# Products of the second pass in blocks of 512 columns, with the odd 32 columns of each tile multiplied apart

## What was changed

The products of tiles 1 to 15 take blocks of 512 columns: three banks hold columns 0 to 1535 of a tile. The last 32 columns of the 15 tiles are gathered in one array of 480 columns by a further VectorE instruction per tile (a second comparison of those columns) and multiplied once per hidden block, in the fourth bank, ahead of that block's product of the last tile. ScalarE copies this bank to one of two small buffers, VectorE takes its statistics, and one DMA per hidden block stores it in 15 places of h_spill, 32 columns (128 bytes) of each partition in each. Stores of the other products end at column 1536; loads of the third pass are as before, and wait for the new stores too. Tile 0 is as before. The second number of BUSY, the unread products after the first sum over partitions, goes from 8 to 4.

```diff
--- before.py
+++ after.py
@@ -40,6 +40,18 @@
+BANK = 512
+BLOCKS = TN // BANK
+TRIM = BLOCKS * BANK
+LEFT = TN - TRIM
+LEFTS = (G - 1) * LEFT
+SETS = T + (G - 1) * BLOCKS + 1
+EARLY_SETS = T + (EARLY - 1) * BLOCKS
+EARLY_COLUMNS = TN + (EARLY - 1) * TRIM
 def pair_of(s):
@@ -53,7 +65,7 @@
-BUSY = (12, 8, 12, 10)
+BUSY = (12, 4, 12, 10)
 PIECES = T * FIRST
@@ -107,7 +119,7 @@
         h_stats = mem[:, o:o + HC * G * T * 6].rearrange("p (m s v) -> p m s v", m=HC, v=6)
-        h_triplets = h_stats.rearrange("p m s (e v) -> p m (s e) v", v=3)
+        h_triplets = h_stats.rearrange("p m s (e v) -> p m (s e) v", v=3)[:, :, 0:2 * SETS, :]
         o += HC * G * T * 6
@@ -119,6 +131,10 @@
         lif2_state = sb("lif2_state", [P, 2, 2 * PN], F32)
+        left_mem = sb("left_mem", [P, KC * LEFTS // 4 + 2 * LEFTS], F32)
+        spikes1_left = left_mem[:, 0:KC * LEFTS // 4].bitcast(F8).rearrange("p (k n) -> p k n", k=KC)
+        left_stage = left_mem[:, KC * LEFTS // 4:].rearrange("p (r n) -> p r n", r=2)
         resid = mem[:, SP2:SP2 + RESIDS * KC * TN].rearrange("p (r u k n) -> p r u k n", r=RESIDS, u=T * PAIR, k=KC)
@@ -142,6 +158,8 @@
         halves = psum[:, :, :].rearrange("p (f t) n -> p f t n", f=2)[:, :, :, 0:PN]
+        banks = [psum[:, 4 * f:4 * f + BLOCKS, :] for f in range(2)]
+        left_bank = [psum[:, 4 * f + 3, 0:LEFTS] for f in range(2)]
         by_sample = psum[:, :, :].rearrange("p (f t) (b n) -> p f (t b) n", f=2, b=PAIR)[:, :, :, 0:N]
@@ -179,6 +197,10 @@
         h_counted = sem("h_counted")
+        left_done = sem("left_done")
+        left_read = sem("left_read")
+        left_counted = sem("left_counted")
+        left_stored = [sem(f"left_stored{r}") for r in range(2)]
         early_part = sem("early_part")
@@ -248,7 +270,13 @@
                     sp.wait_ge(g1_read, j + 1 - FIRST)
-                sp.dma_start(h_spill[s, m, :, :], stage[:, j % STAGES, :]).then_inc(h_stored[j % STAGES], 16)
+                cols = TN if s == 0 else TRIM
+                sp.dma_start(h_spill[s, m, :, 0:cols], stage[:, j % STAGES, 0:cols]).then_inc(h_stored[j % STAGES], 16)
+            def store_left(m):
+                sp.wait_ge(left_read, m + 1)
+                sp.dma_start(h_spill[1:G, m, :, TRIM:TN].rearrange("s p n -> p s n"),
+                             left_stage[:, m % 2, :].rearrange("p (s n) -> p s n", n=LEFT)).then_inc(left_stored[m % 2], 16)
@@ -257,6 +285,8 @@
                     sp.wait_ge(h_stored[j % STAGES], 16 * (j // STAGES + 1))
+                    if n > 0:
+                        sp.wait_ge(left_stored[m % 2], 16 * (m // 2 + 1))
                 if u < UNITS:
@@ -288,6 +318,9 @@
             for i in range(END_JOBS):
+                s, m = JOBS[LAST * HC + i]
+                if s == G - 1:
+                    store_left(m)
                 store_hidden(LAST * HC + i)
@@ -295,6 +328,8 @@
                 sp.wait_ge(h_stored[r], 16 * len(JOBS) // STAGES)
+            for r in range(2):
+                sp.wait_ge(left_stored[r], 16 * HC // 2)
             load_hidden(UNITS + 4)
@@ -379,8 +414,18 @@
                     act.wait_ge(h_stored[j % STAGES], 16 * (j // STAGES))
-                act.activation(stage[:, j % STAGES, :].rearrange("p (t n) -> p t n", t=T), halves[:, j % 2, :, :], ACT.Copy
-                               ).then_inc(g1_read, 1)
+                if JOBS[j][0] == 0:
+                    here, there = halves[:, j % 2, :, :], stage[:, j % STAGES, :].rearrange("p (t n) -> p t n", t=T)
+                else:
+                    here, there = banks[j % 2], stage[:, j % STAGES, 0:TRIM].rearrange("p (i n) -> p i n", n=BANK)
+                act.activation(there, here, ACT.Copy).then_inc(g1_read, 1)
+            def keep_left(m):
+                act.wait_ge(left_done, m + 1)
+                if m >= 2:
+                    act.wait_ge(left_counted, m - 1)
+                    act.wait_ge(left_stored[m % 2], 16 * (m // 2))
+                act.activation(left_stage[:, m % 2, :], left_bank[m % 2], ACT.Copy).then_inc(left_read, 1)
@@ -448,6 +493,9 @@
             for i in range(END_JOBS):
+                s, m = JOBS[LAST * HC + i]
+                if s == G - 1:
+                    keep_left(m)
                 keep_hidden(LAST * HC + i)
@@ -629,6 +677,8 @@
                 dve.wait_ge(lif1_step, (s + 1) * LIF1_OPS)
+                dve.tensor_scalar(spikes1_left[:, :, (s - 1) * LEFT:s * LEFT],
+                                  x_ring[:, s % XRING, T - 1, PAIR - 1, :, N - LEFT:N], 1.0, None, ALU.is_ge, saturate=False)
                 dve.tensor_scalar(spikes1[:, s % SPIKE_RING, :, :].rearrange("p k (u n) -> p u k n", n=N),
@@ -637,11 +687,20 @@
                     dve.wait_ge(g1_read, j + 1 - FIRST)
-                for t in range(T):
-                    if j < FIRST:
-                        dve.wait_ge(first_read, t * FIRST + j + 1)
-                    ins = dve.bn_stats(h_stats[:, m, s * T + t, :], stage[:, j % STAGES, t * PN:(t + 1) * PN])
+                if s == 0:
+                    for t in range(T):
+                        if j < FIRST:
+                            dve.wait_ge(first_read, t * FIRST + j + 1)
+                        ins = dve.bn_stats(h_stats[:, m, t, :], stage[:, j % STAGES, t * PN:(t + 1) * PN])
+                else:
+                    for i in range(BLOCKS):
+                        ins = dve.bn_stats(h_stats[:, m, T + (s - 1) * BLOCKS + i, :],
+                                           stage[:, j % STAGES, i * BANK:(i + 1) * BANK])
                 ins.then_inc(h_counted, 1)
+            def count_left(m):
+                dve.wait_ge(left_read, m + 1)
+                dve.bn_stats(h_stats[:, m, SETS - 1, :], left_stage[:, m % 2, :]).then_inc(left_counted, 1)
@@ -669,11 +728,11 @@
-                late = h_triplets[:, m, 8 * EARLY - 1, :]
-                link(dve.bn_aggr(h_moments[:, m, :], h_triplets[:, m, 0:8 * EARLY, :].rearrange("p s v -> p (s v)")))
-                dve.memset(late[:, 0:1], float(EARLY * TN)).then_inc(early_part, 1)
+                late = h_triplets[:, m, 2 * EARLY_SETS - 1, :]
+                link(dve.bn_aggr(h_moments[:, m, :], h_triplets[:, m, 0:2 * EARLY_SETS, :].rearrange("p s v -> p (s v)")))
+                dve.memset(late[:, 0:1], float(EARLY_COLUMNS)).then_inc(early_part, 1)
                 dve.tensor_copy(late[:, 1:2], h_moments[:, m, 0:1]).then_inc(early_part, 1)
-                dve.tensor_scalar(late[:, 2:3], h_moments[:, m, 1:2], float(EARLY * TN), None, ALU.mult
+                dve.tensor_scalar(late[:, 2:3], h_moments[:, m, 1:2], float(EARLY_COLUMNS), None, ALU.mult
                                   ).then_inc(early_part, 1)
@@ -747,7 +806,7 @@
                 for m in range(2 * q, 2 * q + 2):
-                    link(dve.bn_aggr(h_moments[:, m, :], h_triplets[:, m, 8 * EARLY - 1:, :].rearrange("p s v -> p (s v)")))
+                    link(dve.bn_aggr(h_moments[:, m, :], h_triplets[:, m, 2 * EARLY_SETS - 1:, :].rearrange("p s v -> p (s v)")))
                 link(dve.tensor_tensor(t2[:, at], h_moments[:, at, 1], inv_squared[:, at], ALU.mult))
@@ -765,6 +824,9 @@
             for i in range(END_JOBS):
+                s, m = JOBS[LAST * HC + i]
+                if s == G - 1:
+                    count_left(m)
                 count_hidden(LAST * HC + i)
@@ -776,6 +838,7 @@
                     dve.wait_ge(early_part, 3 * HC)
+                    dve.wait_ge(left_counted, 2 * FINAL.index(i) + 2)
                     moments(FINAL.index(i))
@@ -888,21 +951,37 @@
                 ins.then_inc(first_done, 1)
+            def left_product(m):
+                if m >= 2:
+                    pe.wait_ge(left_read, m - 1)
+                n = 0
+                for w in (w1_hi, w1_lo):
+                    for k in range(KC):
+                        ins = pe.matmul(left_bank[m % 2], w[:, k, m * P:(m + 1) * P], spikes1_left[:, k, :],
+                                        start=(n == 0), stop=(n == 2 * KC - 1))
+                        n += 1
+                ins.then_inc(left_done, 1)
             for j, (s, m) in enumerate(JOBS):
                     pe.wait_ge(spikes1_ready, s + 1)
+                if s == G - 1:
+                    left_product(m)
                 if j < FIRST + 2:
                     pe.wait_ge(g1_read, j - 1 - FIRST)
+                here = halves[:, j % 2, :, :] if s == 0 else banks[j % 2]
+                size = PN if s == 0 else BANK
                 n = 0
                     for k in range(KC):
-                        for t in range(T):
-                            ins = pe.matmul(halves[:, j % 2, t, :], w[:, k, m * P:(m + 1) * P],
-                                            spikes1[:, s % SPIKE_RING, k, t * PN:(t + 1) * PN],
+                        for i in range(T if s == 0 else BLOCKS):
+                            ins = pe.matmul(here[:, i, :], w[:, k, m * P:(m + 1) * P],
```

(1 more changed line is left out.)

## What the kernel has to compute

```python
T, B, C, H, N = 4, 32, 384, 1536, 196
def lif(x_seq):                       # scan over the 4 time steps
    def step(v, x):
        v = v + (x - v) / TAU
        s = spike_fn(v - V_TH)        # 1.0 where v >= V_TH
        return (v * (1.0 - s), s)
...
h = batchnorm(group_norm(x), fc2_gamma, fc2_beta)
h = lif(h)
h = jnp.einsum('tbcn,hc->tbhn', h, fc1_w) + fc1_b[None, None, :, None]
h = batchnorm(h, fc1_gamma, fc1_beta)   # mean and variance over t, b and n
h = lif(h)
out = x + jnp.einsum('tbhn,ch->tbcn', h, fc2_w) + fc2_b[None, None, :, None]
```

## The kernel as it stood

| what | number |
|---|---|
| median of 3 runs | 1670.61 us (1669.63 to 1671.38) |
| profiled execution | 1669.08 us, its span 1667.2 us |
| busy PE, VectorE, ScalarE | 1560.5, 1376.6, 826.5 us |
| L904, second pass's products, 128x392 | 4512 from 141.2 to 894.3 us |
| L643, statistics of 392 columns | 768, 555 ns each |
| L382, copy from PSUM, 1568 columns | 188, 1476 ns each |
| stores to h_spill | 192 of 784 KB, 3.9 us to landing (median) |
| the same, 800 to 850 us | 12, 3.5 / 6.6 / 10.3 us (least, median, most) |
| DMA queue q10 (small packets) | 9840 packets, 2.36 MB, 1.0% of 16 engines' span |
| chain of waits, share of the span | PE 85%, VectorE 7%, L923 44%, L904 40% |

### Profiler output for the unedited kernel

One profiled execution on the slowest core, in us unless ns is written; L12 is line 12 of the kernel. 1 busy time (PEld: TensorE's weight loads), 2 busy tenths in 40 slices (PEclk: granted clock), 3 DMA queues, 4 the chain that ended last, 5 costly groups with the idle time before them and its releaser, 6 DMA issues.

```text
span 1667.2 us, 23037 instructions
## 1 busy us (share of the span) xinstructions
PE 1560.5 (94%) x9306; PEld 905.0 (54%) x9306; DVE 1376.6 (83%) x2041; ACT 826.5 (50%) x712; POOL 102.9 (6%) x80
## 2 busy tenths in 40 slices
PE   0139999999999999999999999999999999999999
PEld 0115555555555555555555555555555555555555
DVE  6988867667777787897998999988888998888881
ACT  2307566665555555564554754554455445545530
POOL 0200000000000000000000110111111001111110
PEclk9669999999999999999999999999999999999999
DMA  9955876877556666455997599999999999999965
GB/s 366 395 221 232 294 285 255 281 274 269 230 238 269 252 263 259 199 207 216 339 320 266 195 335 336 337 284 286 287 298 308 316 336 294 287 280 289 302 218 152
DMA packets 132058, 461.39 MB, mean 277 GB/s; under 512 B 18928, under 2 KB 21744, under 8 KB 131952
## 3 DMA queue, kind: packets, MB, share of 16 engines
q1 hardware_dynamic: 105792, 421.43, 65.8%
q0 software_dynamic: 16320, 36.13, 12.1%
q10 hardware_dynamic: 9840, 2.36, 1.0%
HBM read 264.85 MB, written 192.68 MB: 274 GB/s over the span
## 4 chain that ended last, share of the span: by engine, by line
PE 85%; DVE 7%; SPq 3%; DMA 2%; ACT 1%; issue 1%; DVEq 0%; ACTq 0%
PE psum L923 44%; PE psum L904 40%; DVE mem L643 3%; SPq L221 3%; DMA x_mem<-in_x 2%; DVE spikes_mem L518 1%; PE psum L887 1%; ACT x_mem L389 1%; DVE lif_state L727 1%; DVE x_mem L730 1%; DVE spikes_mem L742 1%; SPq L226 0%; DVE h_moments L750 0%; PE psum L862 0%; PE psum L869 0%
## 5 line engine op out<-in xcount | busy, mean ns | idle before, releaser
L904 PE MATMUL psum<-mem 128*128 128x392 fp8e4 x4512 | 752.6, 328 | 0.6 <-ACT mem L382 0.6
L904 PEld LDWEIGHTS psum<-mem 128*128 128x128 f16 x4512 | 436.4, 97 | 316.7 <-issue 1.0
L643 DVE BATCH_NORM_STATS2 mem<-mem 128x6 f32<-128x392 f32 x768 | 377.5, 555 | 155.7 <-ACT mem L382 150.8
L382 ACT ACTIVATE mem<-psum 128x1568 f32<-128x1568 f32 x188 | 277.5, 1476 | 317.0 <-PE psum L904 314.8
L389 ACT ACTIVATE x_mem<-x_mem,affine 128x1568 f32<-128x1568 f32 x192 | 310.5, 1684 | 66.7 <-DMA x_mem<-h_spill 51.8
L727 DVE SCALAR_TENSOR_TENSOR lif_state<-x_mem 128x784 f32<-128x784 f32 x288 | 270.0, 973 | 67.5 <-ACT x_mem L389 67.2
L730 DVE SCALAR_TENSOR_TENSOR x_mem<-lif_state,x_mem 128x784 f32<-128x784 f32 x288 | 268.4, 973 | 0.6
L923 PE MATMUL psum<-mem,w_hi 128*128 128x392 fp8e4 x1152 | 244.3, 328 | 0.0
L923 PE MATMUL psum<-mem,w_lo 128*128 128x392 fp8e4 x1152 | 244.2, 328 | 0.0
L923 PE MATMUL psum<-spikes_mem,w_hi 128*128 128x392 fp8e4 x1152 | 238.5, 328 | 0.9 <-ACT mem L468 0.8
L923 PE MATMUL psum<-spikes_mem,w_lo 128*128 128x392 fp8e4 x1152 | 238.4, 328 | 0.0
(11 more groups left out here) (98 smaller groups left out, 320.2 us busy)
## 6 DMA issues: line engine op xcount, KB each, us to landing
h_spill<-mem SPq DMA_DIRECT2D x192, 784.0 KB, 3.9
x_mem<-h_spill SPq DMA_DIRECT2D x96, 1568.0 KB, 12.0
x_mem<-in_x SPq DMA_DIRECT2D x111, 588.0 KB, 11.7
mem<-in_x POOLq DMA_DIRECT2D x60, 588.0 KB, 11.8
out<-mem SPq DMA_DIRECT2D x60, 588.0 KB, 8.3
mem<-in_x SPq DMA_DIRECT2D x4, 588.0 KB, 13.1
mem<-in_L_conv_fc_w SPq DMA_DIRECT2D x4, 576.0 KB, 13.5
spikes_mem<-in_L_conv_fc_w SPq DMA_DIRECT2D x3, 768.0 KB, 5.7
```

The costliest lines, as they stand in the source:

```text
L382: act.activation(stage[:, j % STAGES, :].rearrange("p (t n) -> p t n", t=T), halves[:, j % 2, :, :], ACT.Copy).then_inc(g1_read, 1)
L643: ins = dve.bn_stats(h_stats[:, m, s * T + t, :], stage[:, j % STAGES, t * PN:(t + 1) * PN])
L904: ins = pe.matmul(halves[:, j % 2, t, :], w[:, k, m * P:(m + 1) * P], spikes1[:, s % SPIKE_RING, k, t * PN:(t + 1) * PN], start=(n == 0), ...
```

## Measured

The edit saved 0.55% of the run time.

The kernel takes 1660.42 us after the change, the median of 6 runs, against 1670.14 us for the kernel before in 6 runs beside them: a ratio of 0.9945, with a 95% interval of 0.9935 to 0.9955, or 9.7 us less. The profiled executions are 1669.08 us before and 1660.71 us after, their spans 1667.2 and 1658.9 us: 8.3 us are to be found in the two traces.

What follows compares the result with a forecast made beforehand. The prediction took PE to bound the second pass: 1670.6 us, less 3.4 for fewer products and 1.0 for fewer unread products, plus 0.4 for stalls, gave 1666.6 us, range 1663 to 1675.

Steps and rivals of the forecast that it cites:

- The direction: Whole kernel: faster by over 0.2% chance 0.52, within 0.2% 0.26, slower by over 0.2% 0.22.
- fewer products: Second pass: 1008 fewer products at 3.33 ns each take 3.4 us off, all on the path.
- fewer unread products: Prologue, second sum on PE: four unread products instead of eight end in time, about 1.0 us off the chain.
- one price of 3.33 ns per product, the same for all: Second pass: each product of 392 columns takes 166.67 ns, 3.33 ns beyond its columns' 163.33 ns at 2.4 GHz.
- twelve unread products of 512 columns: Test of the fixed price: one every 216.5 ns, 3.2 ns beyond 213.33, taken to confirm a price per product.
- some 11 us longer: Stage of the new stores: new products lengthen it by about 11 us, helping DMA absorb most of the stores.
- 0.4 us of new stalls: Stage of the new stores, DMA already 92 to 93% busy: stalls add 0.4 us to the sum.
- The new stores: 12 stores of 1920 pieces of 128 bytes, each some 3.2 us of all 16 engines; most expected to be absorbed.
- the 27 ns taken over from another queue's packets: DMA: queue q10's packets took about 27 ns, used to price a new store at some 3.2 us.

## Looking back

### Why the prediction was wrong

The direction was right and the size was not: 4.0 us were forecast, and 9.7 us came. The main cause of the gain is that the products of the second pass cost less beyond their columns: 752.2 us of them became 745.9, 6.3 us of the 8.3 us that the two profiles differ by. Two prices make this up, the number of products and the place in memory where their columns begin, and the prediction knew only the first. The direction was partly luck: of the two terms that carried it, fewer products are worth 2.5 us and fewer unread products 0.2 us at most, while 3.8 us of place and 2.0 us of vanished waits were not in the sum.

In every experiment named here the second weight is also copied instead of transposed; the second pass of the kernel before takes 752.84 us with the copy and 752.86 without.

- **The step that failed: one price of 3.33 ns per product, the same for all.** It was the mean excess of products of 392 columns over their columns at 2.4 GHz, and it mixes two things. With products of 256 columns, all beginning at multiples of 16 bytes, one followed another after 109.15 ns, and with products of 392 so placed after 165.83 ns: 2.5 ns beyond the columns each time, as for 480 and 512 columns (202.5 and 215.85 ns). That is the price of a product. The rest is the place: with the time steps moved to multiples of 16 bytes and the number of products kept, the mean went from 166.72 to 165.83 ns, 0.89 ns per product, and the kernel from 1669.3 to 1665.7 us.
- **The sum with both.** Number: 1008 fewer products x 2.5 ns = 2.5 us, less than the 3.4 us forecast. Place: the 4320 products that were replaced no longer carry 0.89 ns each, 3.8 us, of which the prediction had nothing. Together 6.3 us, as the traces have it. When the blocks of 512 were moved off by 8 bytes, 4.7 us came back, with the number unchanged; when each was made as two of 256, well placed, 8.1 us came back.
- **Where it could have been seen.** The prediction tested its fixed price on twelve unread products of 512 columns, found 216.5 ns, 3.2 ns beyond 213.33, and called that agreement. By their starts in the trace of before, the first of the eleven steps took 223 ns and the other ten 215.7 on average, 2.4 ns beyond the columns: one long step, hidden in the mean, made 2.4 look like 3.2. The alternation of 165.0 and 168.45 ns stood in the same trace, hidden in the mean of 166.7. The Trainium skill, page "TensorE: Matmul & The Clock Gate", section "Wait — 56ns, not 53.3ns?", gives a fixed cost of about 2.5 ns per matmul at the full clock (215.7 ns for 512 columns); the runs here agree for well-placed operands, and the 166.67 ns of the kernel before, 0.8 ns above that rule, was the sign that something else was in it.
- **Waits of PE in the last tiles: a gain of 2.0 us that the sum had at nothing.** The prediction saw that the stage of the last three tiles becomes some 11 us longer, but used it only as room for DMA, and put down 0.4 us of new stalls. Before, PE started three products 0.77, 0.20 and 0.99 us late: the first and the last waited until ScalarE had emptied PSUM, the second for spikes from VectorE. VectorE was busy 96% of the time from 834 to 894 us, and at the first of these waits ScalarE stood 3.9 us before its own work because VectorE had not its factors ready. With 7.5 us of unread products put into the last tile of the kernel before, all three waits vanished and the kernel lost 5.0 us, not 7.5. With the products of before made faster by their place alone, the waits grew to 3.3 us instead. So multiplying the last 32 columns of all tiles in the last tile also put 14.6 us of PE's work where VectorE and ScalarE were behind. That the fewer statistics of the change played no part is not shown.
- **The new stores: right that they are absorbed, with too high a price.** In the trace of the changed kernel a piece of 128 bytes took 13.0 ns on its DMA engine, against the 27 ns taken over from another queue's packets; a store of 1920 pieces is 1.6 us of 16 engines and not 3.2. PE waited for none.
- **Four unread products fewer: 1.0 us forecast, 0.2 us at most found.** The prediction took it that the sums over partitions in the prologue stood 1.0 us behind eight products that only keep PE busy. In the profile of the changed kernel, with four, these sums did begin 0.85 us earlier, but PE ran them at a granted clock of 1.2 GHz, half of full, and they took 1.54 us instead of 0.80: from the last statistics of x to the first product of the second pass 14.52 us instead of 14.75. With four unread products in the kernel before, it took 1669.15 against 1669.29 us, within the interval. The step took a wait seen in one execution for one that all have: with eight put back into the changed kernel, the same products ran at 2.4 GHz, took 1.90 us instead of 3.19 and delayed nothing.

Not settled: the two profiled executions differ by 8.4 us and the medians by 9.7. The interval of the medians, 7.5 to 10.9 us, takes in both. The kernel before varies from run to run (1668.06 to 1671.83 us in 15 runs), and its profiled execution was 1.1 us under the median of the runs beside the changed kernel. With four unread products its runs lay within 1.6 us and the changed kernel's within 0.5, which points to the prologue's clock, but that was not isolated.

### What to carry to other kernels

Look at the times from one start to the next by position in the inner loop, not at their mean: a mean excess per instruction can be two prices, and a change of block size alters both. Where operands of one byte an element are cut into blocks, choose the pitch so that each begins at a multiple of 16 bytes; that alone, with 8 bytes of padding a block, gave 3.6 us here (by the interval 1.5 to 4.8). The change leaves some of this behind: the third pass's 4608 products of 392 columns alternate between 165.0 and 168.47 ns in the traces before and after, so that by the same 0.89 ns some 4.1 us of PE's time are left there, less what new waits take back; this is an estimate, and no run tried it. Before saying that an added piece of work on the bounding engine costs its duration, see who waits in the stage that receives it: here that engine was the one that waited, and 7.5 us of work cost 5.0.

### What the runs showed of the hardware

- A matmul with one-byte moving columns that begin 8 bytes past a multiple of 16 costs more: 1.44 ns on average with 512 columns, 1.8 ns with 392 where every second one is so placed (places are counted from the start of the allocation that holds the columns; no other distance than 8 was tried). The extra shows partly in the neighbour's time (165.0 and 168.45 ns against 165.83 twice; 215.0, 218.4 and 218.4 in turn against 215.85), so it can't be read from one product. Why was not found. The Trainium skill, page "SBUF — State Buffer", section "Specifications (TRN2)", has lines of 16 bytes and a penalty for each new line; 392 bytes from either place touch 25 such lines, so by the count of lines alone the two would cost the same, which the trace contradicts; 512 bytes touch 32 or 33, so there the count does differ.
- Well-placed products cost 2.5 ns beyond their columns at 256, 392, 480 and 512 columns alike.
- The same instructions of the prologue met either level of PE's clock from one execution to the next. In the changed kernel the granted clock was 0.50 of full, 1.2 GHz, from 113.95 to 116.20 us, while the second sums ran (the last numbers are granted clock, DMA share and GB/s). PE had waited 1.74 us for the input of the first sums, then run them and four unread products, and waited 0.74 us more:

```profile
113.95:116.20 2.25, 1.56 (x7) 1.49 (x8) 0.77 (x3) 0.00 (x0) 0.00 (x0) 0.50 0.00 0
```

and with eight unread products it was 1.00 over the same work:

```profile
113.90:115.30 1.40, 0.92 (x7) 0.84 (x8) 0.58 (x2) 0.00 (x0) 0.00 (x0) 1.00 0.00 0
```

With four of them in the kernel before it was 1.00 as well, so the number of unread products does not decide it by itself:

```profile
114.70:115.90 1.20, 1.11 (x8) 0.94 (x9) 0.23 (x1) 0.17 (x1) 0.00 (x0) 1.00 0.00 0
```
